# Seven magnitudes of an FP4 rounding as two VectorE passes each, in a fused attention and feed-forward layer, with new orders on three engines

### What is the reference?

```python
x = x + attn(layernorm(x), ctx, ctx, mask)      # x: 512x256 per core, ctx: 1024x256, 16 heads of 16
# attn: q, k, v projections with biases; softmax(q k^T / 4 masked) v; output projection
x = x + ffn(layernorm(x))
# ffn: h = silu(lin(x, w_gate)) * lin(x, w_up); lin(h, w_down), inner width 704
def lin(x, w):                                   # both sides are rounded to FP4 first
    return einsum('bsk,nk->bsn', fp4(x), fp4(w))
def fp4(x):                                      # blocks of 16 along the last axis
    scale = maximum(max(abs(block)) / 6, 1e-12)
    xn = block / scale
    return GRID[searchsorted(MID, abs(xn))] * sign(xn) * scale   # GRID 0 .5 1 1.5 2 3 4 6
```

### What was edited?

Seven of the magnitudes (weight pieces 2 to 5, x tiles 0 and 1, the second part of hidden tile 0) are made by VectorE: one pass masks the exponent bits, a second takes the maximum with 1 and multiplies by a constant. The other thirteen stay on ScalarE. The squares of q for the norms ((1,0), (0,1), (1,1)) also go to VectorE, as does the evacuation of the first k half; ScalarE takes the evacuation of k half (1,1) and one of the first turned tiles of x. The orders of ScalarE, VectorE and TensorE are rewritten. Of VectorE's and TensorE's order the diff shows the first part; the rest is of the same kind.

```diff
 
     def parts_of(t):
         return ((0, 384), (384, I)) if t < 2 else ((0, 256), (256, 512), (512, I))
+
+
+    BY_VECTOR = {("h", 0, 1), ("w", 2), ("w", 3), ("w", 4), ("w", 5), ("x", 0), ("x", 1)}
+    W_SCALAR = [k for k in range(NWP + NDP) if ("w", k) not in BY_VECTOR]
+    X_SCALAR = [t for t in range(TT) if ("x", t) not in BY_VECTOR]
+    H_SCALAR = [(t, i) for t in range(TT) for i in range(len(parts_of(t))) if ("h", t, i) not in BY_VECTOR]
 
     def turns_of(t, i):
...
                 return nc.scalar.activation(dst, src, ACT.Identity, bias=bias)
             return nc.vector.tensor_scalar(dst, src, bias, None, ALU.add)
 
+        def squared(eng, dst, src):
+            if eng is nc.scalar:
+                return nc.scalar.activation(dst, src, ACT.Square)
+            return nc.vector.tensor_tensor(dst, src, src, ALU.mult)
+
+        def k00_square(eng):
+            eng.wait_ge(k_high[0][0], 1)
+            squared(eng, ksq[:, 0, :], th[:, 0, :].bitcast(f32)).then_inc(k_squared[0][0], 1)
+
+        def k1_square(eng, h):
+            eng.wait_ge(k_high[1][h], 1)
+            if h == 0:
+                evacuated(eng, ("nk", 0, 0))
+            else:
+                eng.wait_ge(nk01_filled, 1)
+            squared(eng, ksq[:, h, :], th[:, h, :].bitcast(f32)).then_inc(k_squared[1][h], 1)
+
+        def q0_square(eng, a):
+            eng.wait_ge(q0_high[a], 1)
+            squared(eng, qsq[:, a, :], qh[:, 0, a, :].bitcast(f32)).then_inc(q0_squared[a], 1)
+
+        def q_square(eng, m, hf):
+            eng.wait_ge(q_high[m, hf], 1)
+            before = {(1, 0): (0, 0), (0, 1): (1, 0), (1, 1): (0, 1)}[m, hf]
+            evacuated(eng, ("nq",) + before)
+            squared(eng, qsq[:, 0, :], tqh[:].bitcast(f32)).then_inc(q_squared[m, hf], 1)
+
...
                                      accum_out=mask_seen[:, u:u + 1]).then_inc(mask_looked, 1)
 
             def w_magn(k):
-                act.wait_ge(w_scaled, k + 1)
+                act.wait_ge(w_scaled, W_SCALAR.index(k) + 1)
                 if k >= 2:
                     act.wait_ge(w_taken, k - 1)
                 raw = piece(k)[2]
                 nc.scalar.activation(qm[:, k % 2, 0:raw.shape[1]], raw, ACT.Abs, scale=MAGN).then_inc(w_magnitude, 1)
 
             def x_magn(t):
-                act.wait_ge(x_scaled, t + 1)
+                act.wait_ge(x_scaled, X_SCALAR.index(t) + 1)
                 nc.scalar.activation(qx[:, t % 2, :], xq[:, t, :], ACT.Abs, scale=MAGN).then_inc(x_magnitude, 1)
 
             def h_magn(t, i):
                 lo, hi = parts_of(t)[i]
...
                     act.wait_ge(beside_filled, max(BI["th", t - 2, 0], BI["th", t - 2, 1]) + 1)
                     nc.scalar.activation(hg, bank[:, 0:n], ACT.Silu).then_inc(gate_done, 1)
 
-            k0_high_of(eng, 0)
-            k0_square(1)
+            k00_square(eng)
+            k01_square()
+            keep_xt0(eng, 0)
             k0_high_of(eng, 1)
             keep_xt0(eng, 1)
-            k0_square(0)
+            q0_high_of(eng, 0)
+            q0_square(eng, 0)
             q0_high_of(eng, 1)
-            q0_square(1)
-            q0_high_of(eng, 0)
-            q0_square(0)
+            q0_square(eng, 1)
             exp(0, 0)
             exp(0, 1)
             k1_high_of(eng, 0)
-            k1_square(0)
             exp(1, 0)
             exp(1, 1)
             w_magn(0)
             exp(2, 0)
+            k1_square(eng, 0)
+            k1_high_of(eng, 1)
+            w_magn(1)
             exp(2, 1)
             exp(3, 0)
             exp(3, 1)
-            k1_square(1)
+            k1_square(eng, 1)
             exp(4, 0)
             exp(4, 1)
             exp(5, 0)
             exp(5, 1)
             exp(6, 0)
-            q_square(1, 0)
             exp(6, 1)
-            w_magn(1)
             exp(7, 0)
             exp(7, 1)
-            w_magn(2)
+            look(0)
             exp(8, 0)
             exp(8, 1)
+            look(1)
             exp(9, 0)
             exp(9, 1)
-            look(0)
             exp(10, 0)
-            look(1)
             exp(10, 1)
             exp(11, 0)
             exp(11, 1)
-            q_square(0, 1)
             exp(12, 0)
             exp(12, 1)
             exp(13, 0)
             exp(13, 1)
-            q_square(1, 1)
             exp(14, 0)
             exp(14, 1)
-            w_magn(3)
             exp(15, 0)
             exp(15, 1)
             exp(16, 0)
...
             exp(19, 0)
+            exp(19, 1)
             look(3)
-            exp(19, 1)
             exp(20, 0)
             exp(20, 1)
-            x_magn(0)
             exp(21, 0)
             exp(21, 1)
             exp(22, 0)
             exp(22, 1)
             exp(23, 0)
-            w_magn(4)
             exp(23, 1)
             exp(24, 0)
-            gate(0, 0)
             exp(24, 1)
-            w_magn(5)
             exp(25, 0)
             exp(25, 1)
-            gate(0, 1)
+            gate(0, 0)
             exp(26, 0)
-            x_magn(1)
             exp(26, 1)
             exp(27, 0)
+            gate(0, 1)
             exp(27, 1)
-            gate(0, 2)
             exp(28, 0)
             exp(28, 1)
+            gate(0, 2)
             exp(29, 0)
             exp(29, 1)
+            h_magn(0, 0)
             exp(30, 0)
-            h_magn(0, 0)
-            h_magn(0, 1)
             exp(30, 1)
             exp(31, 0)
...
                     return nc.vector.scalar_tensor_tensor(v, m, MAGN, v, ALU.max, ALU.subtract)
                 return nc.vector.scalar_tensor_tensor(blocks_of(v), blocks_of(v), -1.0, each(sc), ALU.mult, ALU.mult)
 
+            def magnitude(name, m, v):
+                behind(name)
+                chained(name, nc.vector.tensor_scalar(m.bitcast(i32), v.bitcast(i32), 0x7F800000, None, ALU.bitwise_and))
+                behind(name)
+                chained(name, nc.vector.tensor_scalar(m, m, 1.0, MAGIC, ALU.max, ALU.mult))
+
+            def w_magnitude_here(k):
+                if k >= 2:
+                    dve.wait_ge(w_taken, k - 1)
+                raw = piece(k)[2]
+                magnitude(("w", k), qm[:, k % 2, 0:raw.shape[1]], raw)
+
+            def x_magnitude_here(t):
+                magnitude(("x", t), qx[:, t % 2, :], xq[:, t, :])
...
             dve.wait_ge(head_ready, 2)
             nc.vector.tensor_reduce(pm[:], headsum[:].rearrange("p (b a) -> p a b", a=NA), AX.X, ALU.add)
             scaled(0)
+            k0_high_of(eng, 0)
             k0_rest_of(0)
-            keep_xt0(eng, 0)
             k0_rest_of(1)
+            peak(("nk", 0, 1))
             keep_v(3)
-            peak(("nk", 0, 1))
+            peak(("nk", 0, 0))
+            q0_rest_of(0)
+            peak(("nq", 0, 0))
+            bounded(0, 0)
+            diagonal(0, 0)
+            weight(1, 0)
+            keep_v(2)
+            q0_rest_of(1)
+            shifts(0, 0)
             weight(0, 0)
-            peak(("nk", 0, 0))
+            weight(1, 1)
             weight(0, 1)
-            peak(("nq", 0, 0))
             keep_v(1)
-            q0_rest_of(0)
-            bounded(0, 0)
             keep_v(0)
-            diagonal(0, 0)
-            keep_v(2)
+            weight(2, 0)
+            k1_rest_of(0)
             weight(0, 2)
-            shifts(0, 0)
-            q0_rest_of(1)
-            weight(1, 0)
             weight(0, 3)
-            weight(1, 1)
-            k1_rest_of(0)
+            keep_v(7)
             stats(1)
-            keep_v(7)
+            weight(1, 2)
+            moments(1)
+            weight(1, 3)
             weight(3, 0)
-            weight(1, 2)
-            weight(2, 0)
-            weight(2, 1)
-            k1_high_of(eng, 1)
             k1_rest_of(1)
-            weight(0, 4)
-            weight(5, 0)
+            weight(3, 1)
             q_high_of(eng, 1, 0)
             q_rest_of(1, 0)
-            weight(5, 1)
             peak(("nk", 1, 0))
-            weight(2, 2)
-            weight(3, 1)
-            weight(1, 3)
+            weight(2, 1)
+            q_square(eng, 1, 0)
+            weight(5, 0)
             keep_v(4)
-            moments(1)
-            weight(0, 5)
+            weight(4, 0)
             keep_v(5)
-            scaled(1)
             peak(("nq", 1, 0))
             peak(("nk", 1, 1))
+            weight(2, 2)
+            weight(0, 4)
+            bounded(1, 0)
+            scaled(1)
+            weight(4, 1)
+            keep_v(6)
+            diagonal(1, 0)
+            weight(3, 2)
+            shifts(1, 0)
             weight(2, 3)
-            bounded(1, 0)
-            diagonal(1, 0)
-            keep_v(6)
-            shifts(1, 0)
-            weight(2, 4)
-            weight(3, 2)
-            weight(1, 4)
+            weight(4, 2)
             keep_xt1(eng)
+            weight(0, 5)
+            weight(3, 3)
             q_high_of(eng, 0, 1)
+            q_square(eng, 0, 1)
             q_rest_of(0, 1)
             o_turn(0, 0)
```

(268 more changed lines are left out.)

4 lines of the change are left out of this document (2 added, 2 removed), and 2 rows, old and new, of the table BESIDE.

### Where does the old version spend its time?

One profiled execution on the slowest core, in us unless ns is written; L12 is line 12 of the kernel. 1 busy time (PEld: TensorE's weight loads), 2 busy tenths in 40 slices (PEclk: granted clock), 3 DMA queues, 4 the chain that ended last, 5 costly groups with the idle time before them and its releaser, 6 DMA issues.

```text
span 141.5 us, 3288 instructions; the slowest of 8 cores (136.9 to 141.5 us)
## 1 busy us (share of the span) xinstructions
PE 123.0 (87%) x1271; PEld 71.1 (50%) x1271; DVE 106.4 (75%) x277; ACT 96.6 (68%) x135; POOL 12.0 (8%) x36
## 2 busy tenths in 40 slices
PE   0569999979998999698898899999999869999980
PEld 0347764535655564365553454455457334457750
DVE  1052779299868576369999988989888999999940
ACT  0401735979996999989999999999950127653400
POOL 4030000000175000000002030000000500000000
PEclk9999999999999999999999999999999999999999
DMA  4885988963538014034700000000000100000021
GB/s 110 224 265 162 198 258 195 329 225 90 125 92 298 7 37 112 3 91 83 276 5 0 5 0 0 5 0 2 5 0 0 37 2 0 5 0 2 0 76 49
DMA packets 7539, 11.93 MB, mean 84 GB/s; under 512 B 1120, under 2 KB 4448, under 8 KB 7520
## 3 DMA queue, kind: packets, MB, share of 16 engines
q1 hardware_dynamic: 6656, 10.62, 27.2%
q10 hardware_dynamic: 864, 1.05, 2.6%
HBM read 7.47 MB, written 0.52 MB: 57 GB/s over the span
## 4 chain that ended last, share of the span: by engine, by line
PE 49%; ACT 14%; DMA 13%; DVE 11%; SPq 5%; issue 4%; POOL 1%; ACTq 1%; DVEq 0%
PE score L1312 22%; PE o_ps L1312 12%; PE bankM L1312 12%; ACT prob L516 12%; DMA xres<-x 6%; DMA cT<-ctx 5%; SPq L354 3%; DMA ql<-tql 2%; SPq L345 2%; PE score L1350 1%; ACT mask_in L521 1%; SPq L336 1%; DVE tql L827 1%; DVE tqh L274 1%; DVE xq L724 1%
## 5 line engine op out<-in xcount | busy, mean ns | idle before, releaser
L516 ACT ACTIVATE prob<-score,bsh 128x1024 f32<-128x1024 f32 x64 | 67.2, 1129 | 6.2 <-DVE bsh L856 3.8
L1312 PE MATMUL o_ps<-prob,v_aug 128*17 128x256 f32 x512 | 32.9, 381 | 1.4 <-ACT prob L516 1.4
L1312 PE MATMUL score<-qh,kS 32*128 32x256 f32 x256 | 20.1, 328 | 1.5 <-ACT prob L516 1.1
L1312 PEld LDWEIGHTS score<-qh,kS 32*128 32x128 f32 x256 | 12.3, 182 | 14.7 <-ACT prob L516 11.0
L1312 PEld LDWEIGHTS o_ps<-prob,v_aug 128*17 128x17 f32 x512 | 12.7, 97 | 13.5 <-ACT prob L516 2.7
L1312 PE MATMUL score<-ql,kS 32*128 32x256 f32 x256 | 16.7, 275 | 0.0
L1312 PE MATMUL score<-cT,wk 128*128 128x256 f32 x16 | 7.8, 658 | 6.2 <-DMA cT<-ctx 6.2
L1312 PEld LDWEIGHTS score<-ql,kS 32*128 32x128 f32 x256 | 12.4, 184 | 0.0
L1312 PE MATMUL bankM<-wguT,xqT 128*128 128x512 f32 (+1 forms) x24 | 11.1, 583 | 0.9 <-DVE xq L944 0.6
L1312 PEld LDWEIGHTS score<-cT,wk 128*128 128x128 f32 x16 | 4.9, 327 | 8.5 <-DMA wk<-w_k 4.8
L1312 PE MATMUL score<-wguT,xqT 128*128 128x512 f32 (+1 forms) x20 | 8.8, 571 | 0.0
(11 more groups left out here) (164 smaller groups left out, 213.1 us busy)
## 6 DMA issues: line engine op xcount, KB each, us to landing
mask_in<-mask SPq DMA_DIRECT2D x4, 512.0 KB, 4.2
wgu_raw<-w_gate_up SPq DMA_DIRECT2D x4, 352.0 KB, 6.6
kS<-th SPq DMA_DIRECT2D x8, 128.0 KB, 2.9
kS<-tl SPq DMA_DIRECT2D x8, 128.0 KB, 2.9
wd_raw<-w_down SPq DMA_DIRECT2D x2, 384.0 KB, 10.0
qh<-tqh SPq DMA_DIRECT2D x12, 64.0 KB, 2.0
ql<-tql SPq DMA_DIRECT2D x12, 64.0 KB, 2.1
wq<-w_q SPq DMA_DIRECT2D x2, 257.0 KB, 6.4
```

The source lines that it names most:

```text
L516: nc.scalar.activation(prob[:, t % NPROB, 2 * p:2 * p + 2, :], score[:, u:u + 2, :], ACT.Exp, scale=SCALE, bias=bsh[:, hf, m, 2 * a + p:2 ...
L1312: return nc.tensor.matmul(out, lhsT, rhs, start=start, stop=stop, skip_group_check=shared)
```

### How fast was the old version?

| | |
|---|---|
| time, median of 3 | 141.9 us (141.8 to 142.43) |
| the profiled execution | 143.28 us, its slowest core's span 141.5 us |
| spans of the other cores | 136.9 to 139.2 us |
| TensorE busy | 123.0 us (87%) |
| VectorE busy | 106.4 us (75%) |
| ScalarE busy | 96.6 us (68%) |
| chain that ended last | TensorE 49%, ScalarE 14%, DMA 13%, VectorE 11% |

### What was expected?

ScalarE and TensorE were taken as nearly full at once from 55 to 100 us. TensorE's 3.75 us plus 0.5 at the start, less 2 for VectorE, was given as 2.2 off 141.9: 139.7 us, range 137.5 to 142.2.

### What happened to the run time?

Change in run time: +1.6%.

The changed kernel takes 144.48 us (median of 4, 143.86 to 145.38) against 142.08 us before (median of 4): a ratio of 1.0156, 95% interval 1.0117 to 1.0194. It is slower by 1.6%. Three of all executions timed here, one each of three kernels, ran with a whole die at 0.82 to 0.90 of the clock and took 156 to 158 us; they are left out of all ratios and counts, and the ratios also leave out executions over 1.5% above the fastest of their kernel.

What follows compares the result with a forecast made beforehand.

Steps and rivals of the forecast that it cites:

- In the tail the change touches only some orders: Feed-forward tail: TensorE and VectorE both full (7.00 of 7.00 us, 118 to 125); only some orders change, no term in the sum.
- Exponentials may start earlier: Kernel start: new orders put the first softmax bound ahead of weight passes, so exponentials may come earlier; 0.5 us gained.
- ScalarE's relief, about 5 us, and TensorE's share of it: From 55 to 100 us: ScalarE, without idle time, loses about 5 us; TensorE can follow by its 3.75 us idle.
- VectorE's price, up to 9.5 us: VectorE's two passes per magnitude plus squares add up to 9.5 us, against 7.5 idle from 55 to 100; 2 us charged.
- Slower by VectorE in the middle: From 70 us VectorE becomes the limit, 5 us added against 2.1 idle; tail starts 1 us later, about 143 us; slower 0.14.

### Why was the prediction wrong?

**What was measured.** The forecast was 139.7 us, faster; the kernel takes 144.48, 1.6% slower than before.

**The main cause.** A few reordered VectorE passes behind the attention, around tiles 2 and 3 of the feed-forward part, make TensorE wait 1.39 us instead of 0.92 for tile 2 of x, and behind that wait the granted clock falls to 0.50 for about 3 us on some of the cores; each drop costs 1.57 us. Since the slowest of eight cores sets the time, some core has it nearly always. With only the order of the whole tail put back the kernel took 142.55 us, 0.9999 of before. Put more narrowly: with a misplaced weight pass mended it took 1.0098 of before, with a drop in 22 of 80 core executions; with just those few VectorE passes put back as well 0.9947, with a drop in 2 of 80 (before: 2 of 296). The second cause is that weight pass: it stands ahead of the first softmax shifts, waits up to 2.1 us for its load, and adds about 1 us in the mean before the first exponential. It brings drops too: with the tail put back and this pass left, 14 of 80 core executions had one. The changed kernel has both, and 20 of 32. With both ends mended the kernel took 141.86 us, 0.9935 of before, magnitudes on VectorE and all.

**"In the tail the change touches only some orders."** This is the step that failed. The prediction had read that TensorE and VectorE are full there and left the tail out of the sum. The reading came from 118 to 125 us alone; before that TensorE idled 0.60 and 0.92 us in the tail, and there the change made it worse. Two full engines mean that every place in the order counts: the tail took 32.74 instead of 32.22 us even where the clock held, 34.3 where it fell, and the time from the last sum to the end 4.73 instead of 4.19, with the last three stores issued within 1.54 us instead of 2.80 (with the tail's order put back it was 4.36). In the mean of the cores that is 1.5 us, where the sum had nothing. Why tile 2 comes later can be read in the order: both projections and both statistics now stand ahead of tile 2's moments, so GpSimd gets them 0.3 us later, and a step of tile 3, moved ahead of tile 2's scaling, makes VectorE wait 0.35 us for the scale that GpSimd makes for tile 3.

**"Exponentials may start earlier."** The prediction gave 0.5 us for the start, since the bound moved ahead of weight passes. It did, but one weight pass went with it whose load had not come. From the square of k to the first exponential the mean went from 8.76 to 9.84 us, and with that pass moved behind it was still 8.86: the gain of 0.5 us was not there either way. The order had been read by what each pass costs and not by when its data arrive.

**ScalarE's relief, about 5 us, and TensorE's share of it.** Right in kind: ScalarE's busy time fell by 3.7 us, from 96.6 to 92.9. From 55 to 100 us TensorE's busy time rose from 42.22 to 43.26 us, compared with a core that had not waited for x. The prediction had taken its 3.75 us of idle time from core 0, which had waited for x and had nearly one more than most others. The middle shrank by 0.74 us on a core without a wait for a load (80.65 to 79.91), where the prediction had 3.75 less 2: mis-sized, by 1 us. From 85 us on TensorE is the limit, with 15.00 of 15 us busy.

**VectorE's price, up to 9.5 us.** Too high: a magnitude of 704 columns took 0.50 + 0.53 us and one of 256 columns 0.29 + 0.29, seven together about 6.1, where the prediction's fourteen passes came to 9.1 before the squares. The bound had been taken from a two-operand pass of 0.87 us. The Trainium skill, "VectorE: DVE Perf Modes", section "Mode 2×_2P — use both read ports for one tensor", says that a pass with one tensor operand in SBUF can use both read ports and go at twice the rate even in fp32, and one with two cannot. The trace agrees: 0.50 and 0.53 us for 704 columns with one tensor, 0.87 with two.

**Slower by VectorE in the middle, named as the strongest way to lose.** That is not what happened in this kernel, but it is what happens without the new orders. With the seven magnitudes alone on VectorE and all orders as before, the kernel took 144.95 us, 1.0182 of before, its middle 83.5 us or more instead of 80.65. With all magnitudes on ScalarE in the new orders the middle was 85.2 us or more instead of 80.45, but about 2 us of that are a wait that came from where one pass was put, and some more is the clock. So the move needs the middle's new order. Whether the new order needs the move is likely but not shown, since no ScalarE order was made for it. The chance of 0.14 for slower was too small for a change that rewrites three orders.

### What carries over to other kernels?

Read a change of order by stage and on all cores, and mend it in parts: here the middle gained 0.7 us and the two ends lost over three times that, and a handful of lines' places were the difference between 1.6% slower and 0.5% faster. Before a pass is put into an in-order engine ahead of something that others wait for, ask when its load lands, not only how long it takes. And look at TensorE's longest waits and at the granted clock behind them: half a microsecond more can cost three times as much, and on eight cores a drop that is rare on one is nearly sure on some.

### What did the runs show of the hardware?

The granted clock has two levels in all these traces, 1.00 and 0.50 (2.4 and 1.2 GHz); other values are stretches that hold both. The Trainium skill, "TensorE: Matmul & The Clock Gate", section "What's actually happening", describes a gate that passes either half or all of the pulses of the 2.4 GHz clock and follows the engine's recent activity; the traces agree on the two levels, and the drops looked at here stood behind waits of TensorE.

What I had not expected is how little idle time can stand ahead of a drop. Ahead of the drop of core 6, TensorE had been idle 0.52 us, then busy 1.98, then idle 1.38 us. By the length of the last wait, over the profiled cores: with 0.91 or 0.92 us in this place none of 48 fell behind it, with 1.38 or 1.39 us 5 of 16, and in the kernel with all magnitudes on ScalarE, with a wait of 2.0 us in the middle, 6 of 8. The wait alone does not decide: cores with the same one, to 0.01 us, differ, and at the start of the kernel one core fell behind 2.39 us while others with 1.35 to 1.95 us did not. What decides among them is not shown. The drop itself cost the same in all five cases in the tail: 34.30 to 34.32 us instead of 32.73 to 32.85.
